# A relational graph layer with a GRU: the VectorE steps of a node block stand at later tile positions

### What does this kernel compute?

```python
def _L3_gnn_ref(h, relvectors, w_ih, w_hh, b_ih, b_hh, edge_src, edge_dst, edge_rel):
    msg = h[edge_src] + relvectors[edge_rel]
    red = jax.ops.segment_sum(msg, edge_dst, num_segments=h.shape[0])
    # _gru_cell(red, h, ...):
    gi = red @ w_ih.T + b_ih
    gh = h @ w_hh.T + b_hh
    i_r, i_z, i_n = jnp.split(gi, 3, axis=-1)
    h_r, h_z, h_n = jnp.split(gh, 3, axis=-1)
    r = jax.nn.sigmoid(i_r + h_r)
    z = jax.nn.sigmoid(i_z + h_z)
    n = jnp.tanh(i_n + r * h_n)
    return (1.0 - z) * n + z * h
...
h = jnp.maximum(_layernorm(x, axis=-1), 0.0)
x = x + _L3_gnn_ref(h, ...)
```

### Which lines change?

Three constants of the schedule are set anew. VectorE's candidate step goes from position 15 to 20, that is, to position 4 of the following block; the tanh from 17 to 21; VectorE's update of the state from 19 to 25. The instructions, their buffers and their semaphores stay as they are.

```diff
-    STAGE, TURN, COPY, RZ, N, SIGMOID, CAND, TANH, STATE = 3, 5, 6, 7, 12, 13, 15, 17, 19
+    STAGE, TURN, COPY, RZ, N, SIGMOID, CAND, TANH, STATE = 3, 5, 6, 7, 12, 13, 20, 21, 25
```

### Where does the old version spend its time?

The page is one execution under the profiler, slowest core; times in us unless marked ns, Lnnn a source line. Parts: engine busy times, 40 slices in busy tenths (PEclk is TensorE's granted clock), DMA queues, the critical chain, the costliest instruction groups (busy, mean ns, idle before and its releaser), DMA issues. The chain is left out here.

```text
span 5243.5 us, 96694 instructions
## 1 busy us (share of the span) xinstructions
PE 3311.2 (63%) x15514; PEld 2528.8 (48%) x15515; DVE 3550.8 (68%) x11880; ACT 1460.5 (28%) x5078; POOL 3632.4 (69%) x4000
## 2 busy tenths in 40 slices
PE   0000030006777777776988898898896877777776
PEld 0000020005556666664777777777794444444443
DVE  9900892108888888886877787777677656666565
ACT  2000001000111111112777777777562111111110
POOL 4777787777777777775666666665577766666663
PEclk9999999999898888987999999999998888888888
DMA  4333335445555555554444444443323333333332
GB/s 125 99 104 101 89 103 110 116 149 159 166 167 164 165 168 164 169 165 119 144 136 136 141 140 135 138 136 118 102 88 98 113 102 97 102 96 100 97 103 71
DMA packets 505835, 654.35 MB, mean 125 GB/s; under 512 B 86320, under 2 KB 381628, under 8 KB 505278
## 3 DMA queue, kind: packets, MB, share of 16 engines
q0 software_dynamic: 150160, 395.04, 25.9%
q1 hardware_dynamic: 355247, 255.58, 17.3%
HBM read 550.22 MB, written 100.06 MB: 124 GB/s over the span
## 5 line engine op out<-in xcount | busy, mean ns | idle before, releaser
L2043 POOL DMA_INDIRECT r_row<-h_rows,r_idx x832 | 805.6, 968 | 393.9 <-PE r_p_s L2084 229.4
L1436 POOL DMA_INDIRECT a_row<-h_rows,a_idx x832 | 792.3, 952 | 408.8 <-issue 200.6
L495 POOL DMA_INDIRECT src_records<-rec,pos_slot x784 | 816.2, 1041 | 311.1 <-issue 237.0
L1022 POOL DMA_INDIRECT s_row<-h_rows,s_rec x832 | 810.3, 974 | 247.9 <-issue 226.0
L1057 PE MATMUL s_sums<-s_row,s_hotw 128*128 128x256 f32 x1664 | 613.5, 454 | 377.6 <-DVE s_hotw L1241 307.8
L2084 PE MATMUL r_p_s<-r_row,r_hot 128*128 128x272 f32 x1664 | 608.6, 479 | 318.0 <-DVE r_row L2220 299.1
L1519 PE MATMUL a_p_q<-nodes,a_hotT 128*128 x1664 | 597.7, 443 | 139.5 <-issue 79.9
L2084 PEld LDWEIGHTS r_p_s<-r_row,r_hot 128*128 128x128 f32 x1664 | 342.0, 225 | 603.5 <-DVE r_row L2220 228.5
L1057 PEld LDWEIGHTS s_sums<-s_row,s_hotw 128*128 128x128 f32 x1664 | 293.8, 216 | 497.5 <-DVE s_hotw L1241 298.1
L1249 DVE TENSOR_TENSOR nodes<-nodes,s_sums 128x385 f32 x832 | 456.0, 548 | 102.4 <-PE s_sums L1058 70.8
L1542 PE MATMUL a_p_s<-a_row,a_masked 128*128 128x257 f32 x1664 | 522.2, 397 | 1.0 <-ACT a_masked L1492 0.5
(11 more groups left out here) (312 smaller groups left out, 6741.3 us busy)
## 6 DMA issues: line engine op xcount, KB each, us to landing
s_rec<-src_records SPq DMA_DIRECT2D x832, 66.0 KB
a_locs<-dloc_rows SPq DMA_DIRECT2D x208, 256.0 KB
rec<-in_edge_attr SPq DMA_DIRECT2D x98, 448.0 KB
s_row<-h_rows,s_rec POOLq DMA_INDIRECT x832
a_row<-h_rows,a_idx POOLq DMA_INDIRECT x832, 2.7
r_row<-h_rows,r_idx POOLq DMA_INDIRECT x832
src_records<-rec,pos_slot POOLq DMA_INDIRECT x784
h_rows<-H SPq DMA_DIRECT2D x7, 896.0 KB
```

The costliest lines, as they stand in the source:

```text
L495: gp.indirect_dma_start(out=src_records, out_offset=bass.IndirectOffsetOnAxis(ap=pos_slot[:, k:k + 1], axis=0), in_=rec[:, k, :], in_offse ...
L1022: gp.indirect_dma_start(out=row[:, k % R, :], out_offset=None, in_=env["h0_rows"], in_offset=bass.IndirectOffsetOnAxis(ap=rec[:, k % R, DS ...
L1436: gp.indirect_dma_start(out=row[:, k, 0:D], out_offset=None, in_=env["h2_rows"], in_offset=bass.IndirectOffsetOnAxis(ap=idx[:, k:k + 1], a ...
L2043: gp.indirect_dma_start(out=row[:, k % R, 0:D], out_offset=None, in_=env["h3_rows"], in_offset=bass.IndirectOffsetOnAxis(ap=idx[:, k:k + 1 ...
```

### How long did it take before?

| what | value |
|---|---|
| time, median of 3 | 5251.02 us |
| the profiled execution: its time, its span | 5245.5 us, 5243.5 us |
| VectorE busy | 3550.8 us (68%) |
| GpSimd busy | 3632.4 us (69%) |
| TensorE busy | 3311.2 us (63%) |
| ScalarE busy | 1460.5 us (28%) |
| TensorE's mean granted clock | 0.923 |
| tile products of this stage (L2084) | 1664 instructions, 608.6 us busy, 479 ns each |

### Did it help?

Change in run time: -3.1%.

The kernel after takes 5079.2 us (median of 8 runs, 5076.27 to 5093.8) against 5245.66 us (median of 8, 5240.6 to 5251.81): the ratio is 0.9685, with a 95% interval of 0.9674 to 0.9695, or 166 us less. It is faster, as forecast, but by more than the range of the forecast allowed. The profiled execution after took 5068.32 us (span 5066.3 us), so its span is 177 us shorter than the one before; that is 11 us more than between the medians, by the chance of that execution.

What follows compares the result with a forecast made beforehand. GpSimd's gathers were taken as the bound, lengthened by some 143 us of waits; less 0.5 to 1 us per turn over some 24 turns, about 120 us saved: 5251 - 120 = 5131 us, range 5095 to 5185.

Steps and rivals of the forecast that it cites:

- VectorE's wait at position 15: VectorE's candidate step: stands 4.3 us for candidate sums TensorE finishes only at its position 14; the change takes this away.
- GpSimd's long pause: GpSimd's gathers: a wait of about 6.4 us per loop turn, ended by TensorE's sum of a tile.
- the rival on the other side: GpSimd's long pause is its own or TensorE's loop return and stays: about 5250 us; chance within 0.2% 0.06.
- GpSimd then sets the pace: After the change GpSimd's gathers bound the stage, each 0.95 us plus 0.30 us of pause.
- the sum: Whole stage: at most 143 us go, less 0.5 to 1 us per turn, so about 120 us saved.
- at most the 143 us go: GpSimd's waits beyond its fixed pause, some 143 us of 367.4 us idle, were the most the change could save.
- The allowance of some 23 us: Left in place: 0.5 to 1 us per turn over some 24 turns, for GpSimd's loop return and slower gathers.
- The lead of the gathers: GpSimd's gathers run up to 16 tiles ahead of TensorE; the prediction gave this no saving.
- The reason given for the loop's return: VectorE's 5.44 us idle at the loop's return follows straight on position 15 of every second block, with TensorE dry.

### Why was the prediction right in its cause and wrong in its size?

**The main cause is VectorE's wait at position 15.** There it waited about 4.3 us in every block for the candidate sums, which TensorE ends only at its position 14; the wait held VectorE one position behind TensorE's, though for the rest of the stream it may run four tiles ahead, and what followed found TensorE without one-hot rows. The wait falls from 214.1 us in 49 blocks to 6.3 us in one. VectorE's idle time ahead of the candidate step (what ended it, us, times), before and after:

```profile
  PE g_p_n L2125: 214.1, 49
  PE g_p_n L2125: 6.3, 1
```

With the candidate step alone moved by one position, from 15 to 16, the wait fell to 79.6 us and the kernel took 5129.33 us, against 5246.26 us before. With it at 20 and the tanh and the state's update close behind, the kernel took 5074.85 us, which is the whole gain (the full change took 5079.2 us). The loop's return is not what the change took away: VectorE sat idle there for 5.2 to 5.6 us per turn before, and after still for 3.7 to 4.9 us, with 0.6 to 1.7 us more behind the first instruction of the turn. What a kernel without the return's idle time and with the wait would take, no run shows.

**That GpSimd's long pause came from TensorE, and not from its own loop return, was right.** The pause of about 6.4 us per turn of the loop vanished; the longest pause between gathers from 4100 to 5030 us, some 22 turns, is 0.3 us. This was also the rival on the other side (the pause is the loop return of GpSimd or TensorE and stays, about 5250 us), and it is refuted: both returns are still there. In the trace before, the gather behind GpSimd's own return waited 2.3 us at most.

**That GpSimd then sets the pace was right.** A gather and its pause are 1.25 us. After the change the 832 tile products of TensorE, first start to last start, take 5038.8 - 4001.6 = 1037.2 us, which is 1.248 us for each of 831 steps; before, 5210.2 - 4009.9 = 1200.3 us. That is why two kernels with unlike waits between VectorE and TensorE end at the same time.

**Where it was wrong: the sum.** Forecast were about 120 us (143 us of waits of GpSimd, less 0.5 to 1 us per turn for its return and slower gathers), measured were 166 us, outside the range of 5095 to 5185 us. The step that failed is "at most the 143 us go": GpSimd's waits were taken for all that the change can save, and the saving was then cut by an allowance. The waits themselves were sized rightly. Three terms were mis-sized or left out, by the two traces:

- The allowance of some 23 us was for a cost that didn't come. GpSimd's idle time fell from 393.9 to 253.9 us, the full 140 us, and the gathers became 9 us shorter in sum (805.6 to 796.4 us) instead of staying as slow: 149 us.
- The lead of the gathers was forgotten. Before, GpSimd ran up to 16 tiles ahead, so that TensorE's last tile product started 19.2 us after the last gather; after, TensorE keeps up with the gathers and its last product starts 5.2 us after the last one. The time that ends the stage is TensorE's, and it gains 14 us more than GpSimd's idle time shows:

In the trace before, the last gather and the last tile products:

```profile
5191.05 0.95 POOL L2043 DMA_INDIRECT r_row<-h_rows,r_idx  x1 [0.30 <-issue]
...
5209.96 0.62 PE L2084 MATMUL r_p_s<-r_row,r_hot 128*128 128x272 f32 x2
```

and in the trace after:

```profile
5033.56 0.95 POOL L2043 DMA_INDIRECT r_row<-h_rows,r_idx  x1 [0.30 <-issue]
...
5038.56 0.62 PE L2084 MATMUL r_p_s<-r_row,r_hot 128*128 128x272 f32 x2
```

- From the last tile product to the end it is 33.3 us before and 27.5 us after, 6 us less. In that stretch the last block's 20 products ran at a granted clock of 0.73 before and 1.00 after, and took 10.1 and 7.5 us of busy time.

149 + 14 + 6 = 169 us by the two traces, against 166 us between the medians; the further 8 us between the two profiled executions lie ahead of the stage. The forecast also started from 5251 us, where the median of 8 runs is 5245.66 us, which put it another 5 us high.

**The reason given for the loop's return was only half right.** The prediction counted the 5.44 us of idle time at the return as a second cause, because it followed straight on the wait. The shift of all positions by 8 separated them and gained nothing (5274.66 us); TensorE still stood still for 3.81 us behind the return. The return hurts where VectorE meets it without rows in hand. With the wait gone the return's idle time stays, but from 4100 to 5030 us TensorE's longest wait for one-hot rows is 1.3 us, where it was 7.5 us. With the later steps and all positions 8 later the kernel is about as fast (5091.62 us), but there the return's idle time is almost gone too (0.6 to 0.9 us per turn), so that run doesn't show how much the place of the return matters.

**What was not priced: the state's update.** Its four operations of 0.43 us stood at position 19, where TensorE waits for VectorE. Moved to 25 with the tanh at 21, and with the wait left in place, they are worth 79 us (5167.7 us). In the change as made they add nothing that can be seen, since the wait alone already brings the stage to the gathers' pace.

### What carries over to other kernels?

In a woven stream of tiles, a step that waits for a result of the other engine is not idle time of the waiting engine alone: it takes away the lead that this engine needs for whatever comes next. Here 208 us less of such waiting were 166 us less of time. Put such a step at a position that the engine can't reach before the result is there, and check first which engine will then set the pace, because two such repairs don't add up beyond it. When the bound moves from a consumer to the producer that feeds it, count the time to the consumer's last piece of work: the producer's lead shrinks, and that is gained too.

### What did the runs show of the hardware?

GpSimd's return to the head of a loop body of 32 gathers can't be seen in its gathers after the change, with 0.30 us between any two. VectorE sat idle at its return in the same loop for 5.2 to 5.6 us per turn before and 3.7 to 4.9 us after; at the same places of the straight turns ahead of the loop it was 0.1 to 1.1 us. Yet this is no fixed price: in the kernel after with all positions 8 later it was 0.6 to 0.9 us, and that kernel alone has 296 packets of instruction loads on its page, where the others have 400 or 401. That the idle time is a wait for the loop's code is a reading that fits these numbers; no run shows it directly.

TensorE's granted clock followed its idle time: over 4.9 us after the dry 7.37 us of the kernel before it was 0.55, near the lower of its two levels (1.2 of 2.4 GHz), and 1.00 in the gate products a little later. The rows of before, and one of the gate products after (stretch, length, then busy us and instructions of PE, PEld, DVE, ACT, POOL; granted clock, DMA share, GB/s):

```profile
4501.10:4506.00 4.90, 4.13 (x9) 2.66 (x10) 4.59 (x18) 0.53 (x2) 2.34 (x2) 0.55 0.09 27
4508.50:4519.00 10.50, 10.50 (x35) 6.18 (x35) 5.60 (x24) 0.96 (x4) 7.94 (x9) 1.00 0.37 109
```

```profile
4481.80:4493.00 11.20, 11.20 (x37) 6.47 (x37) 9.31 (x37) 1.03 (x5) 8.46 (x10) 1.00 0.40 126
```

From 4100 to 5030 us the mean was 0.87 before and 0.97 after. The clock alone doesn't decide: the kernel with all positions of before 8 later had 0.90 there and was no faster than before. How much of the gain came by way of the clock, no run separates; the tile products were busy for 608.6 us before and 562.3 us after. The Trainium skill, "TensorE: Matmul & The Clock Gate", section "HAM oscillation — how this bites in real kernels", describes bursts of matmuls that start again at the lower clock after each long wait; this case's 0.55 after the dry stretch agrees.
